# Loading the expert numbers of a routed MLP turn by turn instead of once per loop pass

**Profiler page.** One profiled execution on the slowest core, in us unless ns is written; L12 is line 12 of the kernel. 1 busy time (PEld: TensorE's weight loads), 2 busy tenths in 40 slices (PEclk: granted clock), 3 DMA queues, 4 the chain that ended last, 5 costly groups with the idle time before them and its releaser, 6 DMA issues. The chain is left out here.

```text
span 1179.5 us, 25714 instructions
## 1 busy us (share of the span) xinstructions
PE 899.2 (76%) x6840; PEld 588.8 (50%) x6841; DVE 736.5 (62%) x2322; ACT 554.9 (47%) x1241; POOL 688.8 (58%) x959
## 2 busy tenths in 40 slices
PE   4577666379999999999999745564349999989884
PEld 1155544246666666666666535454225555554442
DVE  5347888536777777777777636777724444436776
ACT  6425544326566666666666515665314444432110
POOL 6257777657788788887888524777600000007885
PEclk9667876559999999999999755655569999999998
DMA  5000000043444444444444255652242222212222
GB/s 151 20 10 1 1 0 0 1 125 102 133 117 137 138 128 116 130 137 134 123 125 137 77 181 166 199 176 91 72 114 70 68 70 69 68 52 68 74 72 70
DMA packets 135349, 109.80 MB, mean 93 GB/s; under 512 B 14721, under 2 KB 126722, under 8 KB 135298
## 3 DMA queue, kind: packets, MB, share of 16 engines
q1 hardware_dynamic: 112050, 88.65, 26.2%
q10 hardware_dynamic: 19152, 12.17, 3.3%
q0 software_dynamic: 4096, 8.40, 2.5%
HBM read 29.46 MB, written 16.78 MB: 39 GB/s over the span
## 5 line engine op out<-in xcount | busy, mean ns | idle before, releaser
L757 ACT COPY second_sb<-s_ps 128x768 f32<-128x768 f32 x256 | 204.2, 798 | 119.7 <-PE s_ps L642 118.4
L708 DVE TENSOR_TENSOR prod<-s_ps,second_sb 128x768 f32<-128x768 f32 x256 | 232.9, 949 | 13.2 <-ACT second_sb L757 13.2
L1401 POOL DMA_INDIRECT f_routed<-expert_results,f_place_at x64 | 68.5, 1071 | 227.0 <-DVE f_place_at L1357 209.7
L739 POOL TENSOR_SCALAR_AFFINE_SELECT prod<-prod 128x512 f32<-128x512 f32 x256 | 162.4, 634 | 42.8 <-DVE prod L708 40.5
L700 DVE TENSOR_TENSOR rot_parts<-job_ps,rot_table 128x512 f32<-128x512 f32 x128 | 88.5, 692 | 126.2 <-PE job_ps L625 126.2
L625 PE MATMUL job_ps<-n_sb,wproj 128*128 (+1 forms) x512 | 154.8, 427 | 9.1 <-DVE rot_parts L700 8.2
L642 PE MATMUL s_ps<-queries,keys 32*128 32x256 f32 (+1 forms) x2048 | 148.1, 308 | 10.7 <-ACT second_sb L757 7.5
L642 PEld LDWEIGHTS s_ps<-queries,keys 32*128 32x128 f32 x2048 | 106.8, 190 | 84.9 <-ACT second_sb L757 69.1
L730 POOL TENSOR_TENSOR rot<-rot_parts 128x256 f32<-128x256 f32 x128 | 93.6, 731 | 63.7 <-DVE rot_parts L700 63.7
L655 PE MATMUL yT_ps<-prod,vpad 128*32 128x256 f32 (+1 forms) x2048 | 115.0, 344 | 12.7 <-POOL prod L739 12.7
L625 PEld LDWEIGHTS job_ps<-n_sb,wproj 128*128 128x128 f32 x512 | 92.2, 200 | 32.1 <-DVE rot_parts L700 13.4
(11 more groups left out here) (179 smaller groups left out, 1577.0 us busy)
## 6 DMA issues: line engine op xcount, KB each, us to landing
queries<-split SPq DMA_DIRECT2D x192, 128.0 KB, 2.4
keys<-split SPq DMA_DIRECT2D x192, 128.0 KB, 2.4
xs<-expert_rows SPq DMA_DIRECT2D x95, 64.0 KB, 1.8
expert_results<-res ACTq DMA_DIRECT2D x95, 64.0 KB, 1.6
x_sb<-in_L_attn_x SPq DMA_DIRECT2D x16, 256.0 KB, 2.8
xT<-n_sb SPq DMA_DIRECT2D x16, 256.0 KB, 2.4
yT<-n_sb SPq DMA_DIRECT2D x16, 256.0 KB, 2.4
w<-in_routed_gate SPq DMA_DIRECT2D x16, 256.0 KB
```

The costliest lines, as they stand in the source:

```text
L708: dve.tensor_tensor(prod[:, (k // 2) % 2, 2 * (k % 2):2 * (k % 2) + 2, 0:TRI], s1_ps[k % 2][:, :, 0:TRI], second[:, k % 2, :, :], ALU.mult ...
L739: pool.affine_select(tile, tile, pattern=[[0, 2 * J], [1, P]], compare_op=ALU.is_ge, fill=0.0, base=0, channel_multiplier=-1).then_inc(mas ...
L757: act.copy(second[:, k % 2, :, :], s2_ps[:, :, 0:TRI]).then_inc(second_out, 1)
L1401: pool.indirect_dma_start(out=routed[:, par, k * D:(k + 1) * D], out_offset=None, in_=results[:, :], in_offset=bass.IndirectOffsetOnAxis(a ...
```

**Timings so far.**

| | before |
|---|---|
| median of 3 runs, us | 1179.59 (1177.21 to 1179.76) |
| profiled execution, its own time, us | 1181.24 |
| its span in the profile, us | 1179.5 |
| granted TensorE clock, mean of the span | 0.839 |
| TensorE busy over the span (PE) | 899.2 us (76%) |
| expert stage, first matmul to last | 872.5 to 1056.0 us |
| TensorE busy in 890 to 1045 us (the loop's passes) | 141.9 of 155.0 us, clock 1.00 |

**Task.**

```python
x = hidden_states.reshape(-1, 128)
shared_out = swiglu(x, shared_gate_w, shared_up_w, shared_down_w)
logits = x @ gate_w
topk_ids = argmax(logits, axis=-1)
xs = x * sigmoid(max(logits, axis=-1))[:, None]
sorted_x = xs[argsort(topk_ids)]
g = ragged_dot(sorted_x, routed_gate_w, tokens_per_expert)
u = ragged_dot(sorted_x, routed_up_w, tokens_per_expert)
d = ragged_dot(silu(g) * u, routed_down_w, tokens_per_expert)
return shared_out + d[inverse_order]
```

**Modification.** TensorE's program no longer loads seven expert numbers at the head of a pass of four turns (four at the head of an unrolled turn). Each turn loads, at its start, the one number that its down step needs and the one that its gate and up step needs, with an instruction each. What is computed, and the order of the matmuls and waits, stay as they were.

```diff
--- before.py
+++ after.py
@@ -1188,15 +1188,17 @@
         def _(pe):
             pe.wait_ge(weights_in, 4 * NU * 16)
 
-            def experts_of(t, n):
-
-                return load_values(nc, mybir.EngineType.PE, tables[0:1, bass.ds(t + (P - DOWN), n + DOWN - GATE_UP)], NE - 1)
-
-            def turn(t, slot, lo, hi, loaded):
+            def expert_at(t):
+
+                return load_values(nc, mybir.EngineType.PE, tables[0:1, bass.ds(t + P, 1)], NE - 1)[0]
+
+            def turn(t, slot, lo, hi):
                 par = slot % 2
                 q = (par + 1) % 2
-                n, experts = loaded
-                down_expert, gate_expert = experts[n], experts[n + DOWN - GATE_UP]
+                if lo <= DOWN <= hi:
+                    down_expert = expert_at(t - DOWN)
+                if lo <= GATE_UP <= hi:
+                    gate_expert = expert_at(t - GATE_UP)
                 if lo <= DOWN <= hi:
                     u = t - DOWN
                     pe.wait_ge(hidT_sb, u + 1)
@@ -1224,7 +1226,7 @@
                     pe.matmul(gu_ps[q][:, :, :].rearrange("p g i -> p (g i)"), lhsT=xsT[:, q, :],
                               rhs=w13[:, :, :, :].rearrange("p e g i -> p (e g i)")[:, bass.ds(gate_expert * (2 * I), 2 * I)],
                               start=True, stop=True).then_inc(gu_done, 1)
-            turns(pe, turn, NT, SKEW, AHEAD, experts_of)
+            turns(pe, turn, NT, SKEW, AHEAD)
 
         @block.vector
         def _(dve):
```

**After the run.** New time over old: 1.0058, so slower.

| | before | after |
|---|---|---|
| median, us (5 runs each) | 1179.59 (1176.66 to 1180.24) | 1185.74 (1183.31 to 1187.52) |
| ratio to before, 95% interval | | 1.0058 (1.0039 to 1.0078) |
| profiled execution, its own time, us | 1181.24 | 1187.52 |
| its span, us | 1179.5 | 1185.8 |

The kernel became slower by about 6 us.

The account below looks back on a forecast made before the run. The prediction took turns that load within themselves to be bound by TensorE's queue. 21 passes at +0.25 us gave +5.3 us, six unrolled turns -1.3 us, in sum +4 us: 1183.5 us, between 1174 and 1190.

Parts of the forecast that it names:

- A pass: Four turns of the expert stage's loop: 3 x 0.18 - 0.29 = +0.25 us; 21 passes: +5.3 us.
- at the head: Turn with the loop's head: 1.06 us of load goes, about 0.77 us comes, so -0.29 us a pass.
- the other three turns: Loop turns without a load before, two after: bound by the queue, 1.67 to about 1.85 us, +0.18 us each.
- Two loads with their addresses: On TensorE's queue in each turn: 0.67 us for two loads plus about 0.1 us for two addresses.
- The load itself: One value loaded on TensorE's queue, priced at 0.33 us, an estimate from the profile.
- The loop's semaphore values: Values the loop computes in registers, said to add 0.1 to 0.2 us to a turn's queue work.
- The unrolled turns: Six turns outside the loop: a 1.0 us load becomes two of 0.33, about 0.2 us won each, -1.3 us.
- The strongest way to the other side: Both loads hide under the matmuls, three turns stay at 1.67 us, 7.4 us won, 1172 us; faster had chance 0.25.

Follow-up runs that it names:

- second comparison: The changed kernel measured once more, unaltered, against the kernel before: 1184.70 us against 1180.45 us, ratio 1.0037 (1.0022 to 1.0051).

**Why the prediction was right, and where its terms were off.**

The forecast was 1183.5 us, 4 us slower; the two comparisons gave 6.2 us (5 runs on each side) and 4.3 us (11 before, 5 after) more, with ratios of 1.0058 (1.0039 to 1.0078) and 1.0037 (1.0022 to 1.0051).

**The main cause.** In each of the three turns behind a loop head TensorE's in-order queue now carries out two loads of one value with their address instructions, for 0.93, 0.92 and 0.82 us, where it had none. In the kernel before, it stood waiting for VectorE's copy of the hidden values in these turns, for 0.65, 0.79 and 0.93 us (medians of 21 passes), of which 0.06 us pass even where it has nothing to wait for. In the first two turns the loads do not fit into that time: the queue comes to the down step after the copy has ended, and the step's weights follow the copy's end by 0.48 and 0.35 us, where it was 0.13 us. The three turns grew from a mean of 1.68 to 1.85 us (medians 1.773, 1.632, 1.638 to 1.978, 1.854, 1.732), the turn with the head shrank from 2.51 to 2.23 us, and the 21 passes grew from 158.10 to 163.65 us. Taking only one of the two loads back out of the turn, to the head, where one load of 343 ns brings four values, returned the three turns to 1.68 us and the pass to 7.31 us; the kernel took 1175.99 us, 0.9958 (0.9945 to 0.9971) of the time before. With a third load a turn the loop took 32.4 us more than with two, 0.385 us for each load. So the cost has a knee: the first load hides, the second is paid in part, the third in full.

**A pass: +0.25 us forecast, +0.26 us measured.** The prediction took 0.29 us off at the head, for a load of seven values at 1.06 us replaced by two of one value, and that is what was measured (2.514 to 2.226 us). It put 0.18 us on each of the other three turns; 0.17 us was measured as their mean. What carried it there was the unrolled turns of the kernel before: they loaded within the turn, about 1.0 us, and took 1.90 us, so 0.90 us of the queue's other work could be read off before anything was changed.

**Terms inside that sum were off, and that they balanced was luck.** Two loads with their addresses were priced at 0.77 us; the queue took 0.92 us where both have an address instruction. The load itself was near (0.30 us against 0.33), but an address instruction that lasts 46 ns holds the load back by 0.10 us, and another 0.06 us pass behind each load. The loop's semaphore values were put at 0.1 to 0.2 us in every turn. Beside the loads, the queue's work took 1.978 - 0.93 = 1.05 us in the first of the three turns and 1.854 - 0.92 = 0.93 us in the second, against 0.90 us in the unrolled turns: 0.15 and 0.03 us more. Loading from fixed cells, which drops the addresses and computes with the wrong experts, shows what the addresses weigh: the loop fell from 163.64 to 152.67 us, below that of the kernel before, with as many loads. The prediction also took all three turns to be bound by the queue, with the same growth. The third is not: one of its addresses is reused, its loads fit, and its weights follow the copy's end by 0.13 us, as before. It grew by 0.09 us because the step before it starts late: that step's first matmul takes 0.37 us instead of 0.28, and the transpositions, the copy and the next step move back with it.

**The unrolled turns: -1.3 us forecast.** From the first down step to the loop they took 7.81 us before and 7.06 us after, and behind the loop 11.26 and 10.70 us: -1.3 us in sum.

**What the prediction did not have.** Loop and these unrolled turns give 5.5 - 1.3 = 4.2 us in both traces after the change. That the second comparison's 4.3 us are so near is in part chance, as other stretches moved too and nearly cancel. The first four turns of the stage, which the sum left out, took 7.68 us before and 6.97 and 5.78 us in the two traces after. The step from the first transposition to the second, ahead of which a load of 1.19 us stood before, fell from 1.38 to 0.9 us in every trace with loads of one value in these turns; for the rest of the gain a share of the change is not shown, as the clock rose at another moment in each trace (from 878 to 884 us it was 0.94 of full speed before, 0.79 and 1.00 after). Ahead of the stage the first trace after lost 2.6 us and the second 0.1 us: the second, of the same program, had the clock at full speed in the 10 us in which the first had it at 0.53, and other programs with the change, alike up to the expert stage, reached it between 868.4 and 871.8 us. Behind the stage the two traces lost 0.2 and 1.7 us. Neither of these is shown to come from the change.

**The strongest way to the other side** was that both loads hide, for 1172 us. One load does hide, and the kernel that loads only one in the turn took 1175.99 us; of the second a part does not fit.

**What to carry to other kernels.**

Register loads and the arithmetic for their addresses are work of an in-order queue: read from the trace how long that queue stands still in a turn, and move in only as many as fit, one at a time. Spread some and leave the rest in one load of several values that begins at a cell where it is cheap; all at the head and all in the turn were both slower here than the half. An unrolled copy of the loop, if the kernel has one with the other placement, already shows the price in the trace of the kernel before.

**What was not expected of the hardware.**

- A load of one value to TensorE's registers took 296 to 313 ns after the change, apart from the stage's first with 490 ns. A load of four values took 334 to 344 ns in the three unrolled turns before in which it began at a cell whose number is a multiple of four, and 995 to 1190 ns in eleven others: for up to four values the place costs more than the number. In the Trainium skill, "DMA: Bandwidth & Descriptors" gives about 600 ns as the floor of such a load under Latency and other measured facts; the loads of one value from SBUF in this trace are at half of that.
- An address instruction of 46 ns delayed its load by 0.10 us; the 126 of them in the loop came to 11.0 us when they were left out with the loop's dependence, 0.52 us a pass.
